# Products with V for two steps in a row, every second step, on a ring of twelve exponential tiles

## The diff under test

The products with V of step s - 1 no longer stand in each step s. They stand in the even steps alone, where the blocks of steps s - 2 and s - 1 follow one another; odd steps have none. PR grows from 8 to 12 tiles (two steps' tiles to three), and the exponential's wait for its tile is one step looser. To make room, XN2 is moved to where WH and WL are loaded later, with a pad behind them.

```diff
+        XN2 = sb("XN2", [P, TPB, DR], F32, hctx)
         XN3 = sb("XN3", [P, TPB, DR], F32, hctx)
...
+        sb("PAD", [P, 2 * TPB * DR - 8 * DH * D], F32)
...
-        PR = sb("PR", [P, 2 * GH, C], F32)
+        PR = sb("PR", [P, 3 * GH, C], F32)
...
-        XNS = [XN, A, sb("XN2", [P, TPB, DR], F32), XN3]
+        XNS = [XN, A, XN2, XN3]
...
-            act.wait_ge(at["pv"], STEPS * b + step + 1)
+            act.wait_ge(at["pv"], STEPS * b + step)
...
-                nc.scalar.activation(PR[:, n % (2 * GH), 0:cols], STB[n % 2][:, 0:cols], ACT.Exp,
+                nc.scalar.activation(PR[:, n % (3 * GH), 0:cols], STB[n % 2][:, 0:cols], ACT.Exp,
...
-                                       PR[:, (step * GH + h) % (2 * GH), 0:cols],
+                                       PR[:, (step * GH + h) % (3 * GH), 0:cols],
...
-                        if step:
-                            value_pe(pe, b, step - 1)
-                        elif prev:
-                            value_pe(pe, b - 1, STEPS - 1)
+                        for n in (2, 1) if step % 2 == 0 else ():
+                            if step:
+                                value_pe(pe, b, step - n)
+                            elif prev:
+                                value_pe(pe, b - 1, STEPS - n)
...
-            value_pe(pe, NB - 1, STEPS - 1)
+            for n in (2, 1):
+                value_pe(pe, NB - 1, STEPS - n)
```

## What the kernel has to compute

```python
x = x + 0.5 * _L0_ffn_ref(_layernorm(x), router_w, w1, w2, bias)
x = x + _L0_attn_ref(_layernorm(x), wq, bq, wk, bk, wv, bv, wo, bo)
x = x + 0.5 * _L0_ffn_ref(_layernorm(x), router_w, w1, w2, bias)
...
scores = jnp.einsum('bhqd,bhkd->bhqk', q, k) / jnp.sqrt(jnp.float32(HEAD_DIM))
scores = scores + causal
attn = jax.nn.softmax(scores, axis=-1)
out = jnp.einsum('bhqk,bhkd->bhqd', attn, v)
```

## Where the time went without the edit

| what | us |
|---|---|
| median of 3 runs | 1787.16 |
| profiled execution, its time | 1783.58 |
| its span in the trace | 1781.7 |
| TensorE busy | 1519.5 (85%) |
| VectorE busy | 1106.1 (62%) |
| ScalarE busy | 785.9 (44%) |
| exponentials, L1011, 768 of them | 350.3 busy, 223.2 idle before |
| value matmuls, L1026, 1536 of them | 170.3 busy, 0.5 idle before |
| score matmuls, L998, 768 of them | 250.7 busy, 20.9 idle before |
| matmuls for the maxima, L936, 768 of them | 237.8 busy, 20.2 idle before |
| stretch of 640 to 800 us | TensorE 147.61, VectorE 124.16, ScalarE 101.04 busy of 160.00 |

### Profiler output for the unedited kernel

How to read it: one execution, slowest core, us unless ns; L and a number is a source line. 1 busy time by engine, 2 the same in 40 slices (tenths; PEclk the granted TensorE clock), 3 DMA queues, 4 the chain that set the end, 5 groups by cost and what they waited for, 6 DMA issues and landing times. The chain is left out here.

```text
span 1781.7 us, 31517 instructions
## 1 busy us (share of the span) xinstructions
PE 1519.5 (85%) x10048; PEld 1091.1 (61%) x10048; DVE 1106.1 (62%) x2542; ACT 785.9 (44%) x1693; POOL 719.8 (40%) x629
## 2 busy tenths in 40 slices
PE   3538999999974789999988998999963999999996
PEld 3427888888963335435544554444433888888895
DVE  6654444555535878878987798778534654455553
ACT  1123444344422165665564556656632344444441
POOL 2673555555525303401351236030034355555563
PEclk9999999999996699999999999999985999999998
DMA  9327333333224311221122312231012444333341
GB/s 341 119 97 227 94 89 89 94 94 94 24 24 144 117 37 36 86 61 38 55 70 58 101 30 77 68 110 55 26 47 96 118 94 94 92 89 91 94 95 63
DMA packets 129706, 157.35 MB, mean 88 GB/s; under 512 B 15419, under 2 KB 118405, under 8 KB 129488
## 3 DMA queue, kind: packets, MB, share of 16 engines
q1 hardware_dynamic: 104016, 121.70, 21.5%
q0 software_dynamic: 24192, 33.69, 9.8%
q10 hardware_dynamic: 1392, 0.63, 0.1%
HBM read 92.45 MB, written 68.85 MB: 91 GB/s over the span
## 5 line engine op out<-in xcount | busy, mean ns | idle before, releaser
L1011 ACT ACTIVATE PR<-bank 128x512 f32<-128x512 f32 (+3 forms) x768 | 350.3, 491 | 223.2 <-PE bank L1001 164.0
L951 DVE TENSOR_REDUCE MX<-bank 128x1 f32<-128x512 f32 (+3 forms) x608 | 366.2, 656 | 83.8 <-PE bank L940 52.2
L668 POOL DMA_INDIRECT token_sum<-YS,GOAL x120 | 200.8, 1673 | 316.4 <-ACT YS L557 266.6
L582 DVE CAST HH<-GE 128x512 fp32r<-128x512 f32 x256 | 115.4, 451 | 339.1 <-ACT GE L539 336.4
L499 PE MATMUL bank<-W2H,HH 128*128 128x256 f32 x1024 | 291.9, 285 | 19.7 <-DVE HL L584 19.7
L539 ACT ACTIVATE GE<-bank 128x512 f32<-128x512 f32 x256 | 152.0, 599 | 337.8 <-PE bank L486 316.0
L499 PE MATMUL bank<-W2L,HH 128*128 128x256 f32 x1024 | 290.5, 284 | 0.0
L499 PE MATMUL bank<-W2H,HL 128*128 128x256 f32 x1024 | 289.4, 283 | 0.0
L998 PE MATMUL bank<-STQ,STK 99*128 99x512 bf16 (+3 forms) x768 | 250.7, 338 | 20.9 <-ACT PR L1011 12.8
L936 PE MATMUL bank<-STK,STQ 96*128 96x512 bf16 (+3 forms) x768 | 237.8, 347 | 20.2 <-DVE MX L951 15.0
L499 PEld LDWEIGHTS bank<-W2H,HH 128*128 128x128 f32 x1024 | 193.9, 189 | 34.1 <-issue 18.8
(11 more groups left out here) (144 smaller groups left out, 2329.1 us busy)
## 6 DMA issues: line engine op xcount, KB each, us to landing
WRAW<-in_L_ffn_w_dram SPq DMA_DIRECT2D x32, 1024.0 KB, 8.8
XR<-expert_rows SPq DMA_DIRECT2D x32, 518.0 KB, 4.6
qk_parts<-PT SPq DMA_DIRECT2D x32, 384.0 KB, 2.6
STQ<-qk_parts SPq DMA_DIRECT2D x192, 64.0 KB, 2.3
STK<-qk_parts SPq DMA_DIRECT2D x192, 64.0 KB, 2.2
expert_rows<-ZERO SPq DMA_DIRECT2D x16, 518.0 KB, 11.6
token_sum<-X SPq DMA_DIRECT2D x8, 1024.0 KB, 10.6
X<-in_L_attn_x_dram SPq DMA_DIRECT2D x4, 1024.0 KB, 15.8
```

The costliest lines, as they stand in the source:

```text
L582: nc.vector.tensor_copy(HH[:, f % 4, :], GE[:, f % 2, :]).then_inc(s["h_hi"], 1)
L668: nc.gpsimd.indirect_dma_start(out=acc[ph][:, :], out_offset=bass.IndirectOffsetOnAxis(ap=GOAL[:, k, t:t + 1], axis=0), in_=YS[k][:, t, :] ...
L951: nc.vector.tensor_reduce(rows, o, AX.X, ALU.max).then_inc(at["mx_red"], 1)
L1011: nc.scalar.activation(PR[:, n % (2 * GH), 0:cols], STB[n % 2][:, 0:cols], ACT.Exp, scale=SCORE_SCALE).then_inc(at["exp"], 1)
```

## Expected

It took TensorE as attention's fullest engine, also waiting on ScalarE's exponentials through two score banks. Of at most 21 us saved over 96 pairs it counted half, about 11 us, and predicted 1776 us, range 1758 to 1795 us.

## On the chip

Slower: a run takes 0.67% more time than it did.

The changed kernel took 1798.43 us (median of 7 runs, 1796.24 to 1801.77) where the kernel before took 1786.15 us beside it: a ratio of 1.0067, with a 95% interval of 1.0049 to 1.0084. It is slower by about 12 us, outside the forecast range of 1758 to 1795 us.

The account below looks back on a forecast made before the run.

Parts of the forecast that it names:

- Two blocks in a row save 0.22 us a pair, at most 21 us: Attention's value blocks: a second block directly behind the first skips entry and exit, saving 0.22 us in each of 96 pairs.
- the exit: Switch out of the 32-column value products: 0.13 us of each block is not columns, saved once a pair.
- The entry: Switch from a score into the 32-column value products: 0.09 us, saved once a pair.
- In steps with projection, query/key or V jobs TensorE has other work for the odd step, and the saving stays: Attention steps with such jobs: they occupy TensorE in the odd step, so the 0.22 us a pair should stay.
- In plain steps of full width ScalarE's pace gives back most of the saving: Full-width plain steps: ScalarE starves some 0.9 us in even steps, TensorE meets its pace in odd ones; most of 0.22 us returns.
- Half of the 21 us remains: Whole kernel: half of the at most 21 us was counted as saved, about 11 us.
- The other side: Odd steps end in waits for exponentials and auxiliary-bank emptying; 0.2 us net lost a pair, about 1806 us; slower by over 0.5%: 0.20.

## Looking back

### Why the prediction was wrong

The main cause: the value block in the odd step had covered time in which TensorE had to wait anyway, for ScalarE's exponentials and for VectorE to empty the auxiliary bank. Taken out there and put behind another block, it no longer covers them. In attention TensorE's waits for exponentials ahead of its scores grew from 11.7 to 26.0 us. With the pairing alone undone, and the larger ring, the looser wait and the moved buffers kept, the kernel took 1784.24 us against 1798.43 us. To see where, attention was cut into 95 stretches, each from the end of every second value block to the end of the next such block; 75 of them ran at full clock in both profiled executions, before and after.

- *Two blocks in a row save 0.22 us a pair, at most 21 us.* The blocks did become shorter by about that. Two blocks of 512 columns took 1.85 us instead of 2 x 1.00 us, and in 69 of the 75 stretches at full clock the pair is about 0.14 us shorter than its two single blocks, which is the exit; in 96 pairs that would be some 13 us. The entry, 0.09 us in the trace before (8.6 us for 96), was not measured apart in the changed kernel, so the 21 us remain an estimate. In a pair of narrow plain steps the whole of it came off: 4.40 to 4.16 us (batch 3, steps 22 to 24). The Trainium skill says in "TensorEngine Tiling (Array Packing)", section "Key Properties", that a change of the tiling mode drains TensorE; the gaps at entry and exit in the trace before, 0.09 and 0.13 us, agree with it.
- *In steps with projection, query/key or V jobs TensorE has other work for the odd step, and the saving stays.* This is the step that failed. Of the 75 stretches at full clock the 45 that hold such a job became 6.0 us longer together, where 0.22 us saved in each would have made them some 10 us shorter. A job cannot start before VectorE has emptied the auxiliary bank for it. In batch 1 the projection of step 9 started 5.66 us after the pair before, against 5.65 us with the value block in front of it: its wait for VectorE grew from 0.50 to 1.02 us, and a wait for the exponentials of 0.24 us was added ahead of it. The pair of steps went from 8.42 to 9.27 us. With the exponentials cut to half of their columns that number did not move (8.43 and 9.27 us). In other steps with jobs the wait was for the exponentials: with the last query/key projection of batch 1 the pairing cost 0.68 us, and 0.18 us with half exponentials (the next pair of steps gave 0.88 us back with full ones).
- *In plain steps of full width ScalarE's pace gives back most of the saving.* Right: in batch 3 the steps 28 to 30 kept 0.14 us of it (6.75 to 6.61 us), and the steps 30 to 32 nothing (6.53 to 6.56 us). That ScalarE's pace is what gives it back is shown for the second place alone: with half exponentials it saved 0.19 us (6.33 to 6.14 us), the first only 0.02 us (6.50 to 6.48 us). Over the whole kernel the same cut reduced the price of the pairing from 14.2 to 4.6 us (1784.24 and 1798.43 us; cut, 1775.32 and 1779.87 us).
- *Half of the 21 us remains.* In the 75 stretches at full clock nothing remained: they became 5.3 us longer together, the 30 without a job about 0.7 us shorter.
- *The other side, waits for the exponentials and for the auxiliary bank, about 1806 us.* That named the mechanism, with a price that was too high by 8 us.
- *TensorE's clock was not in the sum.* In the last stretch with no maxima and few jobs, the 12 steps took 41.90 us at a granted clock of 0.80 after, 36.29 us at 0.91 before. With spare products in the odd steps of this stretch alone, about 5 us of work, it took 39.80 us at 0.91, and with spare products in all 22 odd steps that have no products for the maxima 38.31 us at 0.96; the same products in this stretch with one block per step made it longer, 36.64 to 40.26 us, though the clock was higher (0.91 to 0.96). That points to the emptied odd step taking part in the loss through the clock too, with one execution of each kernel as the evidence. The Trainium skill, "TensorE: Matmul & The Clock Gate", section "What's actually happening", says that the lower clock is the idle state and that activity lifts it; these stretches agree, with the higher granted clock wherever the spare products ran.

How the 12 us divide between waits at full clock and half clock is not settled. The two profiled executions lie further apart than the medians (spans of 1781.7 and 1799.9 us). Attention is 14.1 us of that, 5.3 us in the 75 stretches at full clock and 8.7 us in the others. Against the profiled execution of the kernel with the pairing alone undone, attention is 8.1 us longer: 4.8 us in 71 stretches at full clock, 3.2 us in the others. So about 5 us of waits at full clock stand in both comparisons, and the part with half clock depends on the execution: the records show 44.4 us of it before and 51.2 us with the pairing undone, at times that are equal within their interval. The cut of the exponentials, too, removes waits and moves the clock at once.

### What to carry to other kernels

Before work is moved on a full engine, ask of the place that it leaves whether the next instruction there could start any earlier. If a wait ends at a fixed time behind it, the move returns nothing there, and its new place pays the whole. A saving at switches between modes is worth what the steps around it can use; here the spread work covered waits that were worth more than the switches it cost. The busy share, 85% before and after, does not show this; the distance between the same event in successive steps does.

### What was not expected of the hardware

The same waits ahead of a pair of value blocks can end in half clock in one execution and in full clock in another. At one place the kernel before ran these instructions (timeline, TensorE):

```profile
1233.58 1.07 PE L1026 MATMUL bank<-PR,V 128*32 128x512 f32 x8
1234.58 0.34 PE L998 MATMUL bank<-STQ,STK 99*128 99x384 bf16 x1
...
1236.21 0.85 PE L1026 MATMUL bank<-PR,V 128*32 128x384 f32 x8
1236.99 0.40 PE L936 MATMUL bank<-STK,STQ 96*128 96x128 bf16 x4
```

The changed kernel ran these:

```profile
1244.76 0.34 PE L1000 MATMUL bank<-STQ,STK 99*128 99x384 bf16 x1 [0.36 <-ACT PR L1013]
...
1245.74 0.34 PE L1000 MATMUL bank<-STQ,STK 99*128 99x256 bf16 x1 [0.26 <-ACT PR L1013]
...
1246.12 3.21 PE L1028 MATMUL bank<-PR,V 128*32 128x512 f32 x16
1249.27 0.40 PE L938 MATMUL bank<-STK,STQ 96*128 96x128 bf16 x4
```

The view by stretch of the changed kernel has the clock of these 3.3 us:

```profile
1246.00:1249.30 3.30, 3.30 (x19) 0.63 (x18) 2.66 (x15) 0.39 (x1) 0.24 (x1) 0.51 0.06 15
```

The pair took 3.15 us (1246.12 to 1249.27) at a granted clock of 0.51, which is the level of 1.2 GHz; at the same place in the groups that kept the full clock the same pair took 1.64 us (829.35 to 830.99). Single blocks lay there before at full clock, 1.00 and 0.78 us. TensorE's waits ahead of the pair were short: 0.83 us for a transpose of the maxima, which stood in the kernel before too, then 0.36 and 0.26 us for exponentials. But the kernel with spare products in the last group alone has the same instructions here, and ran them so:

```profile
1242.51 0.33 PE L973 MATMUL bank<-KC,MX 128*128 128x128 f32 x1 [0.83 <-DVE MX L960]
...
1243.64 0.34 PE L1000 MATMUL bank<-STQ,STK 99*128 99x384 bf16 x1 [0.36 <-ACT PR L1013]
...
1244.62 0.28 PE L1000 MATMUL bank<-STQ,STK 99*128 99x256 bf16 x1 [0.26 <-ACT PR L1013]
...
1244.89 1.71 PE L1028 MATMUL bank<-PR,V 128*32 128x512 f32 x16
```

The view by stretch of that run has the clock of the pair:

```profile
1244.90:1246.54 1.64, 1.64 (x19) 0.42 (x17) 1.64 (x7) 0.38 (x1) 0.00 (x0) 1.00 0.07 16
```

The three waits are the same to 0.01 us, and the pair ran at full clock. So the waits right ahead of a block do not alone decide its clock, and one profiled execution does not tell what a schedule costs through it. And 88 added products, about 19 us of TensorE work, cost no time that can be measured (1798.17 against 1798.43 us).
